# Moving the combine-weight transposes of a vision tower kernel into its expert loop

**Profiler page.** One profiled execution on the slowest core, in us unless ns is written; L12 is line 12 of the kernel. 1 busy time (PEld: TensorE's weight loads), 2 busy tenths in 40 slices (PEclk: granted clock), 3 DMA queues, 4 the chain that ended last, 5 costly groups with the idle time before them and its releaser, 6 DMA issues. The chain is left out here.

```text
span 978.9 us, 17880 instructions
## 1 busy us (share of the span) xinstructions
PE 861.1 (88%) x6209; PEld 620.3 (63%) x6209; DVE 455.3 (47%) x1520; ACT 317.4 (32%) x904; POOL 280.1 (29%) x242
## 2 busy tenths in 40 slices
PE   6899999899999889896997999978466999999991
PEld 6787888766466445555754777747453666666661
DVE  5864555558433222225554688836781222222220
ACT  2544333247433222223143566623101121121210
POOL 1540000000000000000252555520027488888444
PEclk9999999999899999998996899975556999999996
DMA  8999000000189999986500000002015355444222
GB/s 255 282 322 403 2 2 2 1 1 2 48 318 423 421 419 422 420 299 149 176 1 1 1 2 0 1 2 56 21 37 131 77 105 104 97 97 104 39 24 25
DMA packets 60312, 129.52 MB, mean 132 GB/s; under 512 B 26351, under 2 KB 42337, under 8 KB 50641
## 3 DMA queue, kind: packets, MB, share of 16 engines
q1 hardware_dynamic: 30288, 119.20, 33.8%
q0 software_dynamic: 29952, 9.36, 7.0%
HBM read 116.35 MB, written 11.98 MB: 131 GB/s over the span
## 5 line engine op out<-in xcount | busy, mean ns | idle before, releaser
L1810 POOL DMA_INDIRECT out_dram<-yr,put x48 | 105.7, 2203 | 59.2 <-issue 36.3
L1265 POOL MEMSET xg<- 96x74 f32 x1 | 0.2, 158 | 402.4 <-PE bank L1238 402.4
L1797 POOL DMA_INDIRECT zr<-z_rows,take x48 | 66.6, 1388 | 85.6 <-issue 85.6
L1874 PE MATMUL bank<-zTa,w 128*128 128x372 f32 x256 | 90.4, 497 | 0.8 <-DVE zTb L1948 0.8
L1957 DVE TENSOR_TENSOR hT<-sg,bank 128x372 f32<-128x372 f32 x64 | 31.8, 538 | 107.8 <-ACT sg L1918 63.1
L1110 DVE COPY eh<-bank 128x384 f32<-128x384 f32 x32 | 17.8, 558 | 118.3 <-PE bank L1148 118.3
L1874 PEld LDWEIGHTS bank<-zTa,w 128*128 128x128 f32 x256 | 47.5, 194 | 38.2 <-ACT sg L1918 8.4
L1170 PE MATMUL bank<-w2s,eg 128*64 128x192 f32 x768 | 69.4, 330 | 0.0
L1888 PE MATMUL bank<-w2r,hT 128*124 128x192 f32 x384 | 66.1, 329 | 0.8 <-DVE hT L1957 0.8
L1918 ACT ACTIVATE sg<-bank 128x372 f32<-128x372 f32 x64 | 27.3, 478 | 115.8 <-PE bank L1879 115.8
L1888 PEld LDWEIGHTS bank<-w2r,hT 128*124 128x124 f32 x384 | 61.9, 187 | 3.9 <-issue 3.9
(11 more groups left out here) (287 smaller groups left out, 1740.6 us busy)
## 6 DMA issues: line engine op xcount, KB each, us to landing
w1s<-in_w_dram SPq DMA_DIRECT2D x32, 1152.0 KB, 12.8
w2s<-in_w_dram SPq DMA_DIRECT2D x32, 1152.0 KB, 14.9
w<-in_w_dram SPq DMA_DIRECT2D x8, 1024.0 KB, 8.0
xt<-in_x_dram SPq DMA_DIRECT2D x22, 336.0 KB, 8.0
xT<-in_xT_dram SPq DMA_DIRECT2D x22, 333.0 KB, 7.4
ys<-eo SPq DMA_DIRECT2D x64, 48.0 KB, 9.7
w2r<-in_w2r_dram SPq DMA_DIRECT2D x8, 384.0 KB, 4.0
w1s<-ys SPq DMA_DIRECT2D x6, 432.0 KB, 8.6
```

The lines of the kernel that those rows point to most:

```text
L1797: nc.gpsimd.indirect_dma_start(zr[b][:, j, :], None, z_rows, bass.IndirectOffsetOnAxis(ap=take[:, k:k + 1], axis=0), bounds_check=NROW - 1 ...
L1810: nc.gpsimd.indirect_dma_start(rows_out, bass.IndirectOffsetOnAxis(ap=put[:, k:k + 1], axis=0), yr[e % 2][:, j, :], None, bounds_check=OUT ...
L1874: nc.tensor.matmul(bank[to + 2 * part + half][:, 0:HS], w13[b][:, 0, at:at + 128], zTa[b][:, half * HS:(half + 1) * HS], start=True, stop= ...
```

**Starting point.**

| what | before |
|---|---|
| device time, median of 3 runs (lowest to highest) | 981.8 us (980.72 to 984.35) |
| the profiled execution: its own time, its span | 980.72 us, 978.9 us |
| mean granted TensorE clock | 0.916 |
| TensorE matmul, busy over the span | 861.1 us (88%) |
| VectorE, ScalarE, GpSimd busy | 455.3, 317.4, 280.1 us |
| 350 to 400 us (expert loop): TensorE busy, DMA share | 44.38 of 50 us, 1.01 |
| ScalarE: mean copy of half of eh (24), to cT (22) | 484 ns, 359 ns |
| TensorE: the 44 combine transposes | 440.28 to 450.74 us |
| from the start of one pair of them to the next, undisturbed | 0.19 us |
| 440 to 444 us: TensorE busy, granted clock | 1.48 of 4 us, 1.00 |
| 446 to 448 us: TensorE busy, granted clock | 2.00 of 2 us, 0.50 |
| 459 to 461 us: TensorE busy, granted clock | 2.00 of 2 us, 0.50 |

**Reference program.**

```python
xn = _l2norm(x, axis=2)
phin = scale * _l2norm(phi, axis=0)
logits = jnp.einsum('bmd,dnp->bmnp', xn, phin)
d = jax.nn.softmax(logits, axis=1)                      # over the tokens of an image: dispatch
c = jax.nn.softmax(logits.reshape(b_, m_, n_ * p_), axis=-1).reshape(b_, m_, n_, p_)   # over experts: combine
xs = jnp.einsum('bmd,bmnp->bnpd', xn, d)
h = jax.nn.gelu(jnp.einsum('bnpd,ndh->bnph', xs, w1) + b1[None, :, None, :], approximate=False)
ys = jnp.einsum('bnph,nhd->bnpd', h, w2) + b2[None, :, None, :]
y = jnp.einsum('bnpd,bmnp->bmd', ys, c)
```

**Modification.** The spreading, the two transposes and the copy to `cT` of tile t now stand in step t+2 of the expert loop (the spreading one step earlier). The transposes write columns 256 and on of the two banks that take the output products, so the output of a pair waits for the `cT` copy of the same bank. The dispatch logits use one pair of banks instead of two, and wait for the readers of the tile before. The products behind the loop use banks 0 to 3.

```diff
-CB = 3
...
-        cw = [sb(f"cw{b}", [TP, GB + 1, NE]) for b in range(CB)]
+        cw = [sb(f"cw{b}", [TP, GB + 1, NE]) for b in range(2)]
...
-                nc.scalar.activation(cexp[b][:], bank[1 + 5 * b][0:TP, 0:NE], ACT.Exp, bias=cneg[b][:], accum_out=csum[b][:]).then_inc(s_cce, 1)
+                nc.scalar.activation(cexp[b][:], bank[1][0:TP, 0:NE], ACT.Exp, bias=cneg[b][:], accum_out=csum[b][:]).then_inc(s_cce, 1)
...
             def logits(t, q):
                 b = q % 2
                 pe.wait_ge(s_hTc, T + t + 1)
-                if after(t, 2):
-                    pe.wait_ge(s_cce, t - 1)
-                    pe.wait_ge(s_cdl, t - 1)
+                if after(t, 1):
+                    pe.wait_ge(s_cce, t)
+                    pe.wait_ge(s_cdl, t)
...
         def experts_act(act):
...
+            def keep_c(t):
+                act.wait_ge(s_eT, t + 1)
+                nc.scalar.copy(cT[:, t], bank[6 + t % 2][:, 256:256 + 2 * TP].rearrange("p (c q) -> p c q", c=2)).then_inc(s_eTa, 1)
+
             for s in range(NPAIR + 2):
                 if s < NPAIR:
                     copy_h(s)
+                if 2 <= s < T + 2:
+                    keep_c(s - 2)
                 if 0 <= s - 1 < NPAIR:
                     gelu(s - 1)
...
         def experts_dve(dve):
...
+            def spread_c(t):
+                b = t % 2
+                if t >= 2:
+                    dve.wait_ge(s_eT, t - 1)
+                nc.vector.tensor_tensor(cw[b][:], ce[:, t, :].unsqueeze(1).to_broadcast([TP, GB + 1, NE]), image_or_any.unsqueeze(2).to_broadcast([TP, GB + 1, NE]), ALU.mult).then_inc(s_ecw, 1)
...
-                if 1 <= s <= CB:
-                    spread_c(dve, s - 1)
+                if 1 <= s < T + 1:
+                    spread_c(s - 1)
...
         def experts_pe(pe):
...
                 pe.wait_ge(s_dg, p + 1)
-                if p >= 2:
+                if p < T:
+                    pe.wait_ge(s_eTa, p + 1)
+                elif p >= 2:
                     pe.wait_ge(s_do, p - 1)
...
+            def transpose_c(t):
+                b = t % 2
+                pe.wait_ge(s_ecw, t + 1)
+                if t >= 2:
+                    pe.wait_ge(s_do, t - 1)
+                spread = cw[b][:].rearrange("p g n -> p (g n)")
+                nc.tensor.transpose(bank[6 + b][:, 256:256 + TP], spread[:, 0:128], ident[0:TP, 0:TP])
+                nc.tensor.transpose(bank[6 + b][:, 256 + TP:256 + 2 * TP], spread[:, 128:4 * NE], ident[0:TP, 0:TP]).then_inc(s_eT, 1)
+
             for s in range(NPAIR + 2):
                 if s < NPAIR:
                     hidden(s)
+                if 2 <= s < T + 2:
+                    transpose_c(s - 2)
                 if 0 <= s - 1 < NPAIR:
                     transposes(s - 1)
...
         def combine_dve(dve):
-            for t in range(CB, T):
-                spread_c(dve, t)
-
...
         def combine_pe(pe):
-            for part in range(2):
-                pe.wait_ge(s_dc[part], NPAIR)
...
-            for t in range(T):
-                transpose_c(t)
             pe.wait_ge(s_b2, 32)
-            pe.wait_ge(s_db, NPAIR)
-            pe.wait_ge(s_do, NPAIR)
-            pe.wait_ge(s_eTa, T)
...
                 if t >= 4:
                     pe.wait_ge(s_h, 2 * T + t - 3)
-                nc.tensor.matmul(bank[4 + t % 4][0:TP, 0:ED], cT[:, t, 0], e1[t // EB][:, t % EB, :], start=True, stop=False)
+                else:
+                    pe.wait_ge(s_dc[t % 2], NPAIR)
+                nc.tensor.matmul(bank[t % 4][0:TP, 0:ED], cT[:, t, 0], e1[t // EB][:, t % EB, :], start=True, stop=False)
```

More of the change, by code:

```diff
@@ L951, in maxima @@
                     dve.wait_ge(s_cce, t - 1)
-                nc.vector.tensor_reduce(cneg[b][:], bank[1 + 5 * b][0:TP, 0:NE], AX.X, ALU.max, negate=True).then_inc(s_ccm, 1)
-                p = bank[2 + 5 * b][0:NE, 0:TP].rearrange("p (g m) -> p g m", g=GB)
+                nc.vector.tensor_reduce(cneg[b][:], bank[1][0:TP, 0:NE], AX.X, ALU.max, negate=True).then_inc(s_ccm, 1)
+                p = bank[2][0:NE, 0:TP].rearrange("p (g m) -> p g m", g=GB)
                 nc.vector.tensor_reduce(dmax[b][:], p, AX.X, ALU.max).then_inc(s_cdm, 1)
@@ L1012, in logits @@
                 pe.wait_ge(s_hTc, T + t + 1)
-                if after(t, 2):
-                    pe.wait_ge(s_cce, t - 1)
-                    pe.wait_ge(s_cdl, t - 1)
+                if after(t, 1):
+                    pe.wait_ge(s_cce, t)
+                    pe.wait_ge(s_cdl, t)
                 for c in range(2):
-                    nc.tensor.matmul(bank[1 + 5 * b][0:TP, 0:NE], hnT[b][:, c, :], phin[:, c, :], start=(c == 0), stop=(c == 1))
+                    nc.tensor.matmul(bank[1][0:TP, 0:NE], hnT[b][:, c, :], phin[:, c, :], start=(c == 0), stop=(c == 1))
                 for c in range(2):
-                    last = nc.tensor.matmul(bank[2 + 5 * b][0:NE, 0:TP], phin[:, c, :], hnT[b][:, c, :], start=(c == 0), stop=(c == 1))
+                    last = nc.tensor.matmul(bank[2][0:NE, 0:TP], phin[:, c, :], hnT[b][:, c, :], start=(c == 0), stop=(c == 1))
                 last.then_inc(s_cl, 1)
@@ L1096, in hidden_bank @@
             return bank[2 * b + part][:, 0:HALF_HID].rearrange("p (j k) -> p j k", j=HB // 2)
[L1098 to L1102, removed]
         def experts_dve(dve):
@@ L1192, in combine_sp @@
                     sp.dma_start(e1[1][0:NE, hi % EB], ys_of[:, B - 1, :]).then_inc(s_el[k], 16)
-        def combine_act(act):
-            for t in range(T):
-                act.wait_ge(s_eT, t + 1)
-                nc.scalar.copy(cT[:, t], bank[t % 4][:, 0:2 * TP].rearrange("p (c q) -> p c q", c=2)).then_inc(s_eTa, 1)
         def combine_dve(dve):
-            for t in range(CB, T):
-                spread_c(dve, t)
             def residual(t):
                 dve.wait_ge(s_ey, t + 1)
-                nc.vector.tensor_tensor(h[:, t, :], h[:, t, :], bank[4 + t % 4][0:TP, 0:ED], ALU.add).then_inc(s_h, 1)
+                nc.vector.tensor_tensor(h[:, t, :], h[:, t, :], bank[t % 4][0:TP, 0:ED], ALU.add).then_inc(s_h, 1)
             def stats(t):
@@ L1236, in product @@
                     pe.wait_ge(s_h, 2 * T + t - 3)
-                nc.tensor.matmul(bank[4 + t % 4][0:TP, 0:ED], cT[:, t, 0], e1[t // EB][:, t % EB, :], start=True, stop=False)
-                nc.tensor.matmul(bank[4 + t % 4][0:TP, 0:ED], cT[:, t, 1], e2[t // EB][:, t % EB, :], start=False, stop=True).then_inc(s_ey, 1)
+                else:
+                    pe.wait_ge(s_dc[t % 2], NPAIR)
+                nc.tensor.matmul(bank[t % 4][0:TP, 0:ED], cT[:, t, 0], e1[t // EB][:, t % EB, :], start=True, stop=False)
+                nc.tensor.matmul(bank[t % 4][0:TP, 0:ED], cT[:, t, 1], e2[t // EB][:, t % EB, :], start=False, stop=True).then_inc(s_ey, 1)
             for t in range(T):
@@ L2000, in _ @@
             experts_act(act)
-            combine_act(act)
             near_act(act)
```

**Effect.** New time over old: 1.0053, so slower.

The changed kernel takes 990.24 us (median of 17 runs, 985.4 to 1001.77), the kernel before 984.47 us in the runs beside it (17 runs, 976.48 to 993.16). The ratio is 1.0053 with a 95% interval of 1.0027 to 1.0079, so the change costs about 5 us. The ratio leaves out the few runs that took over 1.5% longer than the fastest of their kernel, so it is not exactly the quotient of the two medians. The profiled execution took 988.6 us with a span of 986.7 us, 7.8 us more than the span of before.

A forecast was written before the change was run, and what follows sets the result against it. Weight loads (DMA) set the expert loop's pace, 5.8 us a step. Nothing gained, about 1 + 0.5 + 1 us lost, slack taking half a microsecond: 981.8 + 2 = 983.8 us, range 979.5 to 989.0.

The forecast's parts named there:

- the price of the single pair in dispatch: Dispatch: logits wait for the exponential of the tile before, 0.3 us for each of some three tiles; later tiles have room.
- a lower clock only behind the expert loop: Behind the expert loop: TensorE idles longer, so some products may run at 1.2 GHz and take twice as long, 0.5 us.
- the copy to cT on ScalarE would delay the output product: Expert loop: output waits for cT behind eo, starting near 363.3 instead of 362.08; TensorE's 5.2 us work still fits 5.8 us.
- the first steps, not yet held by DMA: Start of the expert loop: these steps lose 0.2 to 0.3 us each, about 1 us.
- Behind the loop: no gain: Behind the loop: transposes and copies go, but tile 3's product waits another 4.00 us for its load; gain 0.
- a way to a gain: Behind the loop: last ys store lands earlier, tile 3's 4.00 us wait goes, 977.5 us; chance of over 0.5% faster 0.10.

**Why the prediction was right in its direction and too small in its size.**

**The outcome and its main cause.** 983.8 us was forecast, 2 us more than before, in a range up to 989.0; measured were 990.24 us against 984.47 us, a ratio of 1.0053 (1.0027 to 1.0079), 5.2 us by that ratio. Of the 6.4 us between 983.8 and 990.24, 2.7 are the level of the kernel before, which took 981.8 us in the three runs that the forecast started from; the other part is the loss that the sum put too low. The chances had favoured a time within 0.5% (0.72, against 0.18 for slower by more); the measured 0.53% lies just outside, and its interval reaches to both sides. The loss is made in the dispatch stage. There the change puts the logits of all tiles into one pair of PSUM banks, so that the second tile's logits wait for the first tile's exponential, and that stands behind a 1.28 us table load on ScalarE. TensorE idles for 2.19 us and then runs at 1.2 GHz for some 10 us; the stage takes 70.7 us instead of 63.7 us. The single pair alone, put into the kernel before, gave 1.0042 (1.0002 to 1.0081). With two pairs put back and all the rest of the change kept it was 1.0013 (0.9977 to 1.0049), and with the single pair kept but the table loaded early 1.0012 (0.9972 to 1.0053). These last two intervals overlap with that of the change; the lengths of the dispatch stage are clearer, 64.0 and 63.9 us against 70.7. The same early load in the kernel before gave no gain (1.0028, 0.9992 to 1.0063).

**The step that failed: the price of the single pair in dispatch.** The forecast took the wait of the logits for the exponential as "0.3 us for each of some three tiles", 1 us in all; the dispatch lost 6.7 us from its first to its last logits. The 0.3 us was right as a price of the wait once the table is loaded: with the table loaded early the first tiles came 0.35, 0.32 and 0.31 us later than in the kernel before. But the price was read from the second exponential (its read-out ends 0.4 us after its start, not the 0.5 of the forecast) and the third logits. One tile earlier the trace of before showed the table load at 200.57, the first exponential at 201.86, and the second logits already at 200.60. The same wait there moves the second logits from 3.24 to 5.01 us after the first, 1.8 us, of which the table load makes 1.4.

**What the sum lacked: the clock in dispatch.** The forecast counted with a lower clock only behind the expert loop. After the 2.19 us of waiting the third and fourth logits followed in 5.92 and 5.52 us. With dummy matmuls, whose results nobody reads, in that wait, and the wait itself unchanged (the second logits again 5.01 us after the first), they followed in 3.56 us each with the clock at 1.00, and the ratio fell to 0.9989 (0.9958 to 1.0019), an interval wholly below that of the change. So of 6.7 us that the first tiles lost in the profiled execution, 2.4 are the waits (1.8 and twice 0.3) and 4.3 the clock. How much the clock makes on average is less sure: the single pair alone had a shorter spell of it in its trace, some 3.4 us, and the stage lost 4.4 us. Twice the filling, which held TensorE over 1 us too long, gave 1.0067 (1.0037 to 1.0098), a little more than the 3.5 us explain that it cost in the stage. What the other executions with that filling did remains open, since only the fastest was profiled. Each kernel has one trace, so how often the spell comes, and how long it lasts on average, is not shown.

The Trainium skill, page "TensorE: Matmul & The Clock Gate", section "Part 1: The HAM clock gate", has the lower clock as the default state, from which activity releases the engine. The traces agree with the second half: after 2.19 us without work the granted clock was 0.50, and with most of that time filled with dummy work it stayed at 1.00. That the lower one is the default no run here shows.

The Trainium skill, page "ScalarE: Activation LUTs", section "What ACT_TABLE_LOAD costs", puts a load at about 1283 ns plus about 1380 ns of draining. The load took 1.28 us here as well, but the exponential started 0.02 us behind it (202.36, 1.28 long, then 203.66), and the copy ahead of it ended 0.02 us before it. No second part is seen, and the measurement decides.

**The expert loop: right in its steps, too dear in its sum.** The forecast was that the copy to cT on ScalarE would delay the output product by some 1.2 us without making the 5.8 us step longer, since DMA sets the pace, and that the first steps, not yet held by DMA, would lose 0.2 to 0.3 us each, about 1 us. In the trace the output product starts 1.2 us later against the copy of the pair's output, TensorE waits 0.55 us for cT there, the step stays at 5.81 us, and waiting for weights went down from 12.9 to 5.0 us in the whole loop. The first steps did lose 0.20 us each (5.20 us where it was 5.00), over ten steps 1.9 us. But the loop took that back later, where the waits for weights shrank: from the first to the last hidden product it is 169.9 us against 170.0. So the forecast's price per step was right, and what it missed is that this loss doesn't reach the end of the loop. This stretch took 169.6 to 171.2 us in the three profiled executions with the old loop and 168.4 to 170.4 us in the five with the new one, so a remainder of less than 1 us would not show.

**Behind the loop: no gain, as forecast.** The transposes went, 10.48 us of idle time took their place, and the fourth product still waited for its load: 17.4 us after the last output product, 17.2 before. The lower clock came here too (0.50 from 455 to 460 us), but the stretch from the last hidden product to the last combine product is 40.2 us against 40.1, so the forecast 0.5 us is not seen. The forecast also named a way to a gain, an earlier landing of the last store, at 977.5 us; 981.8 less the 4.00 us of that wait is 977.8, and the losses of the sum were left out of it. It did not come about. From one profiled execution to the next the fourth product came 16.4 to 18.8 us after the last output product, without an order by kernel, so half a microsecond either way would not show here.

**What to carry to other kernels.**

When a double buffer is given up, look at the first use of it and not only at the steady state: what the pipeline hid once, here a table load of 1.28 us, becomes a wait. A gap of 2 us on TensorE can cost more afterwards, by the lower clock, than the gap itself, even where the work before it was dense (3.57 of 4 us); here 4.3 us behind a 2.19 us gap. If the wait can't be avoided, dummy work that fills it and ends before it does can be worth its place; here it took the ratio from 1.0053 to 0.9989. Moving work from behind a wait for data into a loop with slack frees engine time, but no time on the path while the same load still ends last.

**What the runs showed of the hardware that was not expected.**

The lower clock followed an idle time of only 2.19 us, and its spell differed between executions of the same pattern: 0.51, 0.50 and 0.71 in three stretches of 4 us after the change (some 10 us in all), 0.78 and 0.80 in two with the single pair alone (some 3.4 us). Behind the expert loop, by contrast, a spell of half clock around 10.48 us of idle time left the stretch only 0.1 us longer: the products of the first three tiles were done before the load that the fourth waits for, and behind that load the kernel before had a spell of its own (0.50 from 459 to 461 us). Dispatch, with the clock at 1.00, is repeatable to 0.01 us (54.17, 54.17 and 54.16 us from the first to the last logits in three kernels with the same order of waits), while the whole kernel before ranged over 976.48 to 993.16 us in 17 runs.
